# A three-part network on one core: the second mixture's preparation done inside the recall, cores on two banks, logits on row halves

## What was changed

`moe_phase` no longer opens one block: it hands out its steps and a `main` block. For the first mixture `main(True)` runs all as before. For the second, loading, the fold of the weights, batch 0's and 1's normalisation, and batch 0's logits, ranking, gates and spreading are called from within the recall's block, on buffers of the recall that are read no more; both parts are now one stage. Cores of the last two batches alternate between `p_y` and one of the score banks. Logits of odd tiles use the lower half of the rows and a second bank, in both mixtures, for which the gate weights are loaded twice.

```diff
 # in moe_phase
+            for q in range(2):
+                sp.dma_start(gw_raw[q * D:q * D + D, :], gate_w).then_inc(w_in, 16)
...
-                for t in range(NT):
-                    last = nc.tensor.matmul(p_g[:, t * E:t * E + E], xd[0:D, b % 3, t * P:t * P + P], gw[0:D, :], start=True, stop=True)
+            for t in range(NT):
+                r, out = slice(t % 2 * D, t % 2 * D + D), (own["p_g"], own["p_l"])[t % 2]
+                last = nc.tensor.matmul(out[:, t // 2 * E:t // 2 * E + E], xd[r, b % 3, t * P:t * P + P], gw[r, :], start=True, stop=True)
...
-                    nc.vector.tensor_copy(logit[:, :, :].rearrange("p t e -> p (t e)"), p_g[:, 0:NT * E]).then_inc(misc_free, 1)
-                    dve.wait_ge(misc_free, gate_use(b, 3) + 1)
+                for r, bank in enumerate((own["p_g"], own["p_l"])):
+                    n = (NT + 1 - r) // 2
+                    nc.vector.tensor_copy(logit[:, r::2, :], bank[:, 0:n * E].rearrange("p (t e) -> p t e", e=E)).then_inc(looked, 1)
+                dve.wait_ge(looked, 2 * b + 2)
+                dve.sem_inc(misc_free, 1)
...
+        def fold_weights():
             pe.wait_ge(w_in, 16 * LOADS)
+            raw = w1_raw[:, :, :].rearrange("p r h -> p (r h)")
             for k in range(2):
+                nc.tensor.matmul(own["fold"][k][:, 0:512], less_last[:, :], raw[:, k * 512:k * 512 + 512], start=True, stop=True)
+            nc.tensor.matmul(own["fold"][2][:, 0:E], less_last[:, :], gw_raw[:, :], start=True, stop=True).then_inc(folded, 1)
 # in recall_answer_block
+        own["fold"] = (p_a[:, :, :].rearrange("p t d -> p (t d)"), p_v[:, :, :].rearrange("p t d -> p (t d)"), p_last[:, :])
+        own["p_g"], own["p_l"] = p_t, p_r
+        core_bank = lambda b, k: p_s[:, 0, :] if b >= B - 2 and k % 2 else p_y
+        AFTER = NT * B
...
 # sync
+            load_experts()
             for b in range(RATES, B):
                 spread_rate(b)
+            sp.wait_ge(weighed, NT * 5)
+            sp.wait_ge(gated, KW * 5)
+            spread_gates(0)
 # gpsimd
             for b in range(B + 3):
                 if 1 <= b <= B:
                     a_scale(b - 1)
+                if b == B - 1:
+                    pool.wait_ge(weighed, NT * 4)
+                    pool.wait_ge(stated, FULL * 4)
+                    set_ones()
+                    rstd_of(0)
+                if b == B:
+                    rstd_of(1)
 # tensor
-                pe.wait_ge(gated, KW * b + k)
-                nc.tensor.matmul(p_y[:, 0:CH], dyT[:, f, :], laT[:, a * CH:a * CH + CH], start=True, stop=True).then_inc(cored, 1)
+                pe.wait_ge(gated, KW * b + (k if b < B - 2 else max(k - 1, 0)))
+                if b >= B - 2:
+                    pe.wait_ge(masked, NT * B)
+                nc.tensor.matmul(core_bank(b, k)[:, 0:CH], dyT[:, f, :], laT[:, a * CH:a * CH + CH], start=True, stop=True).then_inc(cored, 1)
...
+            fold_weights()
             score(0)
             turn_x(0, 0)
             for n in range(NT * (B + 2)):
...
+                if AFTER + 2 <= n <= AFTER + 4:
+                    turn_tokens(0, n - AFTER - 2)
+                if n == AFTER + 5:
+                    logits(0)
+                if n == AFTER + 8:
+                    turn_gates(0)
 # scalar
+            keep_weights()
             x_copy(0, 0)
             for n in range(NT * (B + 2)):
...
+                if n == AFTER:
+                    double(0)
+                if AFTER + 2 <= n <= AFTER + 4:
+                    untangle(0, n - AFTER - 2)
+                if n == AFTER + 5:
+                    double(1)
+                if n == AFTER + 7:
+                    soften(0)
+                if n == AFTER + 8:
+                    keep_gates(0)
 # vector
             for n in range(NT * (B + 3)):
                 b, t = divmod(n, NT)
+                if n == AFTER - 6:
+                    measure(0)
+                if n == AFTER - 5:
+                    gather(0)
+                if n == AFTER - 2:
+                    normalise(0)
+                if n == AFTER:
+                    measure(1)
+                if n == AFTER + 1:
+                    gather(1)
+                if n == AFTER + 5:
+                    normalise(1)
+                if n == AFTER + 6:
+                    rank(0, 0)
+                if n == AFTER + 7:
+                    rank(0, 1)
+                    choose(0, 0)
+                if n == AFTER + 8:
+                    choose(0, 1)
 # in experts_memory_stage
+        place = {
+            "c_wide": x_all[:, 0:4, :, :].rearrange("p (s r) f t -> p s (r f) t", s=2),
+            "c_rows": x_all[0:8, 4, :, :],
+            "xd": xn_all[:, 0:6, :, :].rearrange("p (s h) t d -> p s (h t d)", s=3),
+            "flat": vn_all[:, 0, :, :],
+            "cen": vn_all[:, 1, :, :],
+            "xn": vn_all[:, 2:4, :, :].rearrange("p h t d -> p (h t d)").rearrange("p (t q d) -> p t q d", q=2, d=D),
+        }
+        own, second_experts, steps = moe_phase(g, c, "n_", 8, 256, ..., None, g.hid, True, None, place)
+        recall_answer_block(g, x_all, vn_all, rate_scr, own, steps)
+        second_experts(False)
 # in build
-            if stage in (attention_stages, experts0_memory_stage):
+            if stage is attention_stages:
                 g.free_sems()
```

More of the change, by code:

```diff
@@ L1062, in tile_of @@
         return b, a, k // HALVES, k % HALVES
[L1064 to L1097, removed]
@@ new lines, in moe_phase @@
+    sb = lambda n, s, d=F32: place[n] if n in place else c.enter_context(nc.sbuf_tensor(pre + n, s, d))
+    w1_raw, w1 = sb("w1_raw", [P, PR, H]), sb("w1", [P, PR, H])
+    w2 = sb("w2", [P, E, HALVES, D])
+    gw_raw, gw = sb("gw_raw", [P, E]), sb("gw", [P, E])
+    less_last, fold2 = sb("less_last", [P, P]), sb("fold2", [P, D])
+    b2 = sb("b2", [E, D])
+    c_wide, c_rows = sb("c_wide", [P, 2, PR, SEQ]), sb("c_rows", [E, 2, SEQ])
+    cT, cT_text = sb("cT", [FULL * E, P]), sb("cT_text", [E, TXT])
@@ new lines, in moe_phase @@
+    number = sb("number", [P, EINS])
+    st, mv, rs = sb("st", [P, NT, 6]), sb("mv", [P, NT, 2]), sb("rs", [P, 2, NT])
+    cen = sb("cen", [P, NT, D])
+    flat = sb("flat", [P, NT, D]) if keep is None else None
+    xn = sb("xn", [P, NT, 2, D])
+    xd = sb("xd", [P, 3, NT * P])
+    logit = sb("logit", [P, NT, E])
+    top, top_at, at = sb("top", [P, NT, 8]), sb("top_at", [P, NT, 8], U32), sb("at", [P, NT, 2])
+    gap, gap_e, wt1, wt2, den = (sb(n, [P, NT]) for n in ("gap", "gap_e", "wt1", "wt2", "den"))
@@ L1098, in _, with normal, sync_steps, load @@
+    is1, is2, cw = (sb(n, [P, NT, E]) for n in ("is1", "is2", "cw"))
+    own = {"w_copied": w_copied}
+    LOADS = 4 + 2 + 2
+    def normal(b):
+        return keep[:, b, :, :] if keep is not None else flat[:, :, :]
+    def sync_steps(sp):
+        def load():
             for q in range(2):
@@ L1130, in send_out, with spread @@
[L1130 to L1135, removed]
+        def spread(b):
+            sp.wait_ge(kept, 2 * b + 2)
+            sp.dma_start(c_scr[b, :, 0:TOK].rearrange("e (t p) -> t e p", p=P), cT[:, :]).then_inc(c_sent, 16)
+            sp.dma_start(c_scr[b, :, TOK:SEQ], cT_text[:, :]).then_inc(c_sent, 16)
+            sp.wait_ge(c_sent, 32 * (b + 1))
+            if b >= 2:
+                sp.wait_ge(gated, GATES * (b - 1))
+                sp.wait_ge(summed, UB * (b - 1))
+            for a in range(NC):
+                cols = slice(a * CH, a * CH + CH)
+                for q in range(2):
+                    sp.dma_start(c_wide[q * D:q * D + D, b % 2, :, cols],
+                                 c_scr[b, :, cols].rearrange("(r q) t -> q r t", q=2)[q:q + 1, :, :].to_broadcast([D, PR, CH])).then_inc(c_in[b % 2][a], 16)
+                if a == 0:
+                    sp.dma_start(c_rows[:, b % 2, :], c_scr[b, :, :]).then_inc(c_rows_in[b % 2], 16)
@@ L1143, in _, with pool_steps, set_ones, rstd_of @@
                 sp.wait_ge(sent, 32 * B)
-        @block.gpsimd
-        def _(pool):
+        return load, spread, main
+    def pool_steps(pool):
+        def set_ones():
             nc.gpsimd.memset(xn[:, :, :, D - 1:D], 1.0).then_inc(set_up, 1)
[L1148 to L1156, removed]
+        def rstd_of(b):
+            pool.wait_ge(moments, NT * (b + 1))
+            nc.gpsimd.tensor_tensor(rs[:, 1, :], mv[:, :, 1], g.eps[:, :], ALU.add).then_inc(rstd, 1)
+            pool.wait_ge(rstd, 2 * b + 1)
+            nc.gpsimd.tensor_tensor(rs[:, 0, :], rs[:, 1, :], g.minus_half[:, :], ALU.pow).then_inc(rstd, 1)
+        def main():
+            nc.gpsimd.memset(own["yT"][:, SEQ:NT * P], 0.0).then_inc(set_up, 1)
             for it in range(B):
@@ L1165, in _ @@
                     feed_recall(g, pool, feed, it - 2)
[L1167 to L1180, removed]
-                for t in range(NT):
-                    last = nc.tensor.matmul(p_g[:, t * E:t * E + E], xd[0:D, b % 3, t * P:t * P + P], gw[0:D, :], start=True, stop=True)
```

(256 more changed lines are left out.)

194 lines of the change are left out of this document (39 added, 155 removed).

## The computation

```python
def _L1_attn_ref(embeddings, E, Dx, Dy):          # the memory
    def step(carry, v_prev):
        x_state, rho = carry
        x_t = 0.97 * x_state + relu(v_prev @ Dx.T)
        x_t = x_t / maximum(sum(abs(x_t)), 1e-12)
        a_star = einsum('bdn,bn->bd', rho, x_t)
        y_core = _ln(a_star) @ Dy.T
        y_t = relu(y_core) * relu(x_t)
        v_star = _ln(y_t @ E.T)
        return (x_t, 0.97 * rho + _ln(v_prev)[:, :, None] * x_t[:, None, :]), v_star
    ...

def _L1_ffn_ref(x, Wg, bg, W1, b1, W2, b2):       # the second mixture
    gate_scores = einsum('bsd,ed->bse', x, Wg) + bg
    topk_scores, topk_idx = top_k(gate_scores, 2)
    combine = sum(softmax(topk_scores)[..., None] * one_hot(topk_idx, 8), axis=-2)
    for e in range(8):
        h = relu(einsum('bsd,hd->bsh', x, W1[e]) + b1[e])
        y = einsum('bsh,dh->bsd', h, W2[e]) + b2[e]
        out = out + combine[..., e:e + 1] * y
    return out

h = h + _L1_attn_ref(_layernorm(h), ...)
h = h + _L1_ffn_ref(_layernorm(h), ...)
```

## Where the time went without the edit

| what | value |
|---|---|
| runs | 2170.32, 2162.93, 2173.24 us (median 2170.32) |
| the profiled execution: time, span | 2159.68 us, 2157.6 us |
| TensorE, VectorE, ScalarE, GpSimd busy | 1856.1, 1227.7, 1051.8, 348.2 us |
| granted TensorE clock, mean | 0.912 |

### Its profile

The page is one execution under the profiler, slowest core; times in us unless marked ns, Lnnn a source line. Parts: engine busy times, 40 slices in busy tenths (PEclk is TensorE's granted clock), DMA queues, the critical chain, the costliest instruction groups (busy, mean ns, idle before and its releaser), DMA issues. The chain is left out here.

```text
span 2157.6 us, 41248 instructions
## 1 busy us (share of the span) xinstructions
PE 1856.1 (86%) x15691; PEld 811.8 (38%) x15691; DVE 1227.7 (57%) x3057; ACT 1051.8 (49%) x1975; POOL 348.2 (16%) x330
## 2 busy tenths in 40 slices
PE   6848998989898989898539999998499964999999
PEld 2321222222222222222124444443389942444444
DVE  1439886878786878784025676655566522323231
ACT  1320775767675767677415544444133302455454
POOL 1212000000000000000010364354113430000000
PEclk9965998999999999999859999998799955999999
DMA  5532021111121212100046754610100003242231
GB/s 189 197 78 44 15 36 30 34 28 37 34 37 24 41 33 36 29 17 20 22 91 118 130 101 88 128 36 3 55 32 1 2 0 64 48 88 48 47 78 27
DMA packets 86925, 116.65 MB, mean 54 GB/s; under 512 B 29914, under 2 KB 70964, under 8 KB 84684
## 3 DMA queue, kind: packets, MB, share of 16 engines
q1 hardware_dynamic: 82136, 104.85, 22.8%
q0 software_dynamic: 3104, 8.72, 1.1%
q10 hardware_dynamic: 1492, 0.46, 0.1%
HBM read 95.18 MB, written 18.82 MB: 53 GB/s over the span
## 5 line engine op out<-in xcount | busy, mean ns | idle before, releaser
L779 ACT ACTIVATE b_prob<-b_p_s 128x512 f32<-128x512 f32 x1104 | 570.8, 602 | 328.4 <-PE b_p_s L935 311.8
L800 DVE TENSOR_REDUCE b_m<-b_p_m 128x1 f32<-128x1024 f32 x512 | 603.1, 1219 | 150.6 <-PE b_p_s L935 119.9
L887 PE MATMUL b_p_m<-b_k,b_q 48*64 48x512 bf16 x2048 | 375.8, 421 | 66.3 <-DMA b_k<-qk_scr 22.3
L935 PE MATMUL b_p_s<-b_q,b_k 51*64 51x512 bf16 x2048 | 358.1, 401 | 9.4 <-ACT b_prob L779 8.7
L963 PE MATMUL b_p_o<-b_prob,v_all 128*9 128x512 f32 x2304 | 314.1, 629 | 1.1
L887 PEld LDWEIGHTS b_p_m<-b_k,b_q 48*64 48x64 bf16 x2048 | 94.9, 109 | 451.8 <-DVE b_m L800 261.6
L1290 ACT ACTIVATE d_hidden<-d_p_z 128x704 f32<-128x704 f32 x192 | 135.1, 754 | 131.8 <-PE d_p_z L1207 131.8
L1290 ACT ACTIVATE n_hidden<-n_p_z 128x704 f32<-128x704 f32 x192 | 135.1, 754 | 127.7 <-PE n_p_z L1207 127.7
L1401 DVE TENSOR_TENSOR d_xg<-d_xd,d_c_wide 128x352 f32<-128x352 f32 x192 | 121.2, 654 | 79.1 <-PE d_p_z L1207 55.7
L755 POOL DMA_DIRECT2D sum_scr<-b_sums x48 | 26.3, 547 | 817.5 <-ACT b_sums L770 817.5
L1207 PE MATMUL d_p_z<-d_xg,d_w 64*128 64x352 f32 x768 | 142.2, 485 | 13.6 <-DVE d_xg L1401 13.6
(11 more groups left out here) (292 smaller groups left out, 2148.0 us busy)
## 6 DMA issues: line engine op xcount, KB each, us to landing
d_c_wide<-d_c_scr SPq DMA_DIRECT2D x48, 704.0 KB, 14.6
n_c_wide<-n_c_scr SPq DMA_DIRECT2D x48, 352.0 KB, 8.0
xt<-in_x SPq DMA_DIRECT2D x16, 1024.0 KB, 8.8
sum_scr<-b_sums POOLq DMA_DIRECT2D x32, 256.0 KB, 2.6
b_q<-qk_scr SPq DMA_DIRECT2D x96, 66.0 KB
qk_scr<-a_qk_part SPq DMA_DIRECT2D x24, 256.0 KB, 2.8
k_rate<-rate_scr SPq DMA_DIRECT2D x8, 528.0 KB, 3.8
b_k<-qk_scr SPq DMA_DIRECT2D x16, 198.0 KB
```

The costliest lines, as they stand in the source:

```text
L779: nc.scalar.activation(prob[:, U % PR_RING, 0:w], p_s[:, U % S_RING, 0:w], ACT.Exp, scale=float(D) ** -0.5).then_inc(exp_done, 1)
L800: nc.vector.tensor_reduce(m3[:, x, 0:1], p_m[:, s, :, :].rearrange("p k n -> p (k n)"), axis=AX.X, op=ALU.max).then_inc(rows_free, 1)
L887: last = nc.tensor.matmul(out[e:e + 64, k, :], q_st[s][r, i, t * P + e:t * P + e + 64], k_st[s][r, i, k * WIDE:k * WIDE + WIDE], start=Tru ...
L935: last = nc.tensor.matmul(out[e:e + 64, :], k_st[s][r, q, jt * P + e:jt * P + e + 64], q_st[s][r, q, a * WIDE:a * WIDE + WIDE], start=True ...
```

## Measured

The edit saved 2.5% of the run time.

The changed kernel took 2114.48 us (median of 4 runs, 2100.36 to 2125.46) against 2166.62 us (4 runs, 2152.36 to 2173.24): a ratio of 0.9747, 95% interval 0.9697 to 0.9797 (worked out from the runs; the two medians alone give 0.976). That is faster, by 52 us between the medians; the prediction said 2127 us. A second set of the same pair gave 2107.81 against 2164.67 us, 0.9726 (0.9685 to 0.9768). The profiled execution took 2100.36 us, with a span of 2098.6 us at a mean granted clock of 0.925 (0.912 before).

The account below looks back on a forecast made before the run. Around the change the kernel was taken as a serial chain bound by latency alone. Sum: 2170.3 - 42.5 + 7 - 5 = 2130 us, lowered to 2127 for a clock perhaps held longer; range 2109 to 2142 us.

Parts of the forecast that it names:

- The gap: From the recall's last Pool addition to the second mixture's first expert matmuls: of 43.6 us, about 42.5 us go away.
- The recall's start: TensorE waits for eight more loads and a fold of about 4.4 us; first scores come some 5 us later.
- The recall's last two batches: TensorE gets about 7 us more work, ranking adds 2 us; alternating banks hide twelve 0.71 us waits, giving back 8 us.
- The logits on row halves: Both mixtures: 2 us in each of some fourteen batches; 14 us if half goes, 6 counted, less 1 for a load.
- The full part of the recall: First score to last state copy: VectorE's added statistics cost perhaps 1 us.
- The rival: Second mixture starts at half clock for its first 90 us, giving back 45 us, ending at 2175 us; slower had 0.01.
- the 3 us for the clock: Better filled tails may hold the full clock longer: forecast lowered from the sum's 2130 us to 2127 us.

## Afterwards

### Why the change made the kernel faster, and where the prediction was right and where not

The main cause: the second mixture's preparation (loads, fold of the weights, normalising, logits, gates) was a chain that nothing overlapped, and it now runs beside the last batches of the recall, the memory's block. Between the last addition of the recall and the second mixture's first expert matmul there were 43.6 us, and there are 1.8 us. With the preparation alone put back behind the recall, the gap was 37.0 us and the kernel took 2138.94 us against 2114.48.

The 35 us of preparation aren't all won: beside the recall it costs 9.7 us at the end and 6.5 to 7.1 us at the start, which leaves 18 to 19 us. The two other parts of the change turned out nearly as large: 17.1 us for the recall's last matmuls on two PSUM banks, and 15.3 us for the logits on both halves of the array's rows. Some 5 us more come from the step between stages that is gone.

Point by point:

- The gap. Forecast: 42.5 us less. Measured: 41.8 us less. Right in size. 6.6 us of it aren't the preparation but the stage crossing and the shorter logits: so much shorter was the gap when the preparation stayed behind the recall.
- The recall's start. Forecast: 5 us later, from eight more loads and a fold of 4.4 us. Measured: 7.0 and 6.4 us later, with a fold of 3.9 us. Nearly right.
- The recall's last two batches. Their cores (matmuls that VectorE's gating follows one by one) now alternate between two PSUM banks, with some of the second mixture's work, called foreign here, between them. Forecast: 9 us of foreign work, of which the banks give back 8, so 1 us more. Measured: 7.4 us less. **This step failed**, in the size of the banks' term. It priced twelve waits of 0.71 us with the rest unchanged, and left only 3 us, beside the sum, for a clock that might be held longer. Without foreign work the two batches took 39.5 us with alternating banks, where they took 56.6 us before: 17.1 us for the banks. With the foreign work the banks are worth 10.8 us (60.0 us on one bank, 49.2 on two). The missing part is the clock: on one bank, with the waits, it stood at half level (1.2 GHz of 2.4) through the last batch, and a core took 1.51 us; on two banks it rose among the cores, a core then took 0.83 us, and the last answers ran at full clock too (32 of their matmul instructions in 3.79 us, where they took 7.09 before). The foreign work was sized well: 9.7 us with two banks (39.5 to 49.2). On one bank it cost only 3.4 us (56.6 to 60.0), in one trace: there some of it stood in the waits between the cores, and the clock was full for 6.8 us of it.
- The logits on row halves. Forecast: 6 us, with 14 us named as possible if the halves overlap. Measured: **the second term of the sum that was mis-sized**. With this change alone the stretches were 15.3 us shorter, 8.0 in the first mixture, 6.0 in the second and 1.3 in the gap, and the kernel took 2145.32 us against 2167.36 (0.9909, interval 0.9873 to 0.9945). A batch's logits went from 2.0 to 1.0 us on an engine with nothing idle around them, so all of it counted. The evidence was in the trace before: at full clock the two instructions of a core, 352 columns on all rows, started 0.30 us apart, while the expert matmuls, 352 columns on row halves, passed eight at a time in 1.40 us. One behind the other they would have wanted some 2.4 us, an estimate from the 0.30. The Trainium skill, "TensorEngine Tiling (Array Packing)", under Key Properties, says that different tiles of the array can load weights and multiply in parallel; the trace agrees, with the two matmuls of a pair 0.01 us apart and pairs 0.11 us apart.
- The full part of the recall, from the first score to the last copy of the state. Forecast: 1 us more, for added statistics on VectorE. Measured: 9.0 us more in one trace and 1.4 us less in another of the same kernel. The statistics cost nothing that can be seen. The 9 us are a stretch of over 20 us at half clock on a full TensorE, which began right behind a wait of 1.03 us; in the other trace the same instruction behind the same wait kept the full clock. The Trainium skill, "TensorE: Matmul & The Clock Gate", under What's actually happening, says that one kernel had 6, 11 or 14 matmuls at the low clock at its start, in different runs; the traces here show such a difference in the middle of a kernel, with 184.9 and 174.5 us for the same instructions. What decides it in one execution stays open: no experiment isolated it. The five traces of kernels without the fold of the weights ahead of the first score had no such stretch, two of the three with it had one; that is too few to say whether the fold has a part in it.
- The rival, a second mixture at half clock for 90 us and 2175 us in all: it didn't come. The clock was at full level within 5 us of the first expert matmul, and the stretch took 328.1 us against 334.0.

The prediction's 2127 us were 43 us less (40 by its sum) and the measured medians are 52 us apart (57 us in the second set). The two mis-sized terms, about 8 us at the tail and 9 us in the logits, both went the same way, and 1 to 2 us more at the recall's start and, in some executions, 9 us of low clock took part of it back. That the median lies only 12.5 us from the forecast is in part luck: the 3 us for the clock stood on no row, and the low clock in the full part was not foreseen. The stretches' own sum is 49 us less in the trace with the low clock and 59 us less in the one without.

A version with the fold of the weights in the recall's fifth tile started its scores 5.3 to 5.9 us earlier, but took 2116.93 us (0.9768, interval 0.9741 to 0.9795); its full part was 2.7 us longer than in the changed kernel's trace at full clock (177.2 against 174.5 us). The 2.6 us that are left against that trace (5.3 less 2.7) are small beside the spread between executions: the first mixture already began anywhere from 1078 to 1109 us.

### What to carry to other kernels

Look for stretches in which every engine waits for one chain: the whole of such a chain can be won if its inputs exist early and dead buffers can hold its results. But the same work beside a full engine costs its own busy time: here 35 us of chain cost 16 to 17 us in its new place. When a change closes small waits on TensorE at half clock, price it at both clocks: here the banks were worth 17 us, where the waits alone came to 8. And price small-row matmuls by the time from one to the next in the timeline, not by the listed duration of one.

### What the runs showed of the hardware

- Two matmul instructions with weights of 64 rows and 128 columns on different row halves take no longer than one: 0.11 us a pair with 8 columns moving, at full clock.
- TensorE fell to half clock behind a wait of 1.03 us and stayed there for 23.9 us while it was fully busy, and in another execution of the same instructions it didn't fall at all. Whether the wait had a part in it isn't shown.
- The step between two blocks of one stage left GpSimd idle for 0.31 to 0.48 us; between two stages, where semaphores are freed, it was 6.8 us from the last addition to the first load.
